# Three places instead of two for h, the product ahead of its rounding, in a fused cross-attention and quantised feed-forward kernel

## Chip, cores and metric

The kernel runs on one core of one Trainium2 chip. The metric is the device time of one execution in microseconds (us), the median of 3 runs. Times inside an execution come from a profiled one and are counted from the start of its span.

## What is computed

The input is two sequences of 1024 rows with 256 features each, and a context of 77 rows per sequence. There are two residual stages. The part that the change touches is the second one:

```python
x = x + xattn(layernorm(x), ctx, ...)        # 8 heads of 64
x = x + ffn(layernorm(x), w_gate, w_up, w_down)

def act_quant(x):                            # per row
    scale = 127.0 / clip(max(abs(x), axis=-1), EPS)
    return clip(round(x * scale), -128, 127) / scale
def weight_quant(w):                         # ternary, one scale per matrix
    scale = 1.0 / clip(mean(abs(w)), EPS)
    return clip(round(w * scale), -1, 1) / scale
def bitlinear(x, w): return act_quant(x) @ weight_quant(w).T

g = bitlinear(x, w_gate); u = bitlinear(x, w_up)   # 256 -> 1024
h = square(relu(g)) * u
return bitlinear(h, w_down)                        # 1024 -> 256
```

The quantisation of h needs the largest magnitude of each row of h, so h has to stand complete (128 rows by 1024 values of float32) before its rounding can begin.

## The kernel before

The 2048 rows are cut into 16 tiles of 128 rows, numbered 0 to 15 (LAST is 15). Every engine has its program written out by hand in its own order, and the engines are held together by counting semaphores. Nothing is scheduled by a planner. The attention of all 16 tiles comes first. From about 91 us on, the feed-forward stage follows, again tile by tile; tiles 0 and 1 go in halves (`gated_half`), tiles 2 to 15 whole.

A tile t of the feed-forward stage goes through these steps:

- TensorE multiplies the quantised, transposed x with the gate weights (`gate_up(t, u, GATE)`, L1222), transposes the x of tile t+1, multiplies with the up weights (`gate_up(t, u, UP)`, L1222), and then does the down product of tile t-5 (`down`, L1256). The gate product waits until `gated` of tile t-2 is done, since it takes over its place in PSUM.
- ScalarE computes relu of the gate product into `g_relu` (L620), copies the transposed x of the next tile (L648), squares into `g_sq` (L625), and has two small steps for other tiles: `unit_y` (L655) and `round_x` (L635). `g_sq` has one place, so the square of tile t waits until `gated` of tile t-1 has read it.
- VectorE multiplies the square by the up product in PSUM and writes h into `h_sb` (`gated`, L958), finds the largest magnitude per row (`magnitude_h`, L962), and inverts the step (`invert_step_h`, L976, a 128x1 reciprocal that writes `h_mul`).
- GpSimd (POOL) computes the step from the magnitude (`step_h`, L448), rounds h (`round_h`, L430, reads `h_sb` and `h_mul`, writes `h_rounded`), and narrows the result to bf16 (`narrow_h`, L438, writes `h_q`).
- SyncE's queue issues a transposing DMA of `h_q` (L299), after which TensorE can do the down product of the tile.
- VectorE adds the down product to x (`finish`, L984), and SyncE stores the tile (L303).

The last three tiles are transposed by TensorE instead of a DMA (L1232, L1239).

VectorE's order in a step of its loop `ff_step(t)` is: `magnitude_h(t+1)`, `finish(t-3)`, `gated(t+2)`, `invert_step_h(t+1)`. POOL's order is: `round_h(t)`, `step_h(t+1)`, `narrow_h(t)`; between them stand small steps that prepare the coefficients of the later tiles, at t = 1 to 5 (`x_muls`, `x_steps`, `x_cubes`, `later_h_units`).

`h_sb` has two places, indexed by u = t % 2, and so have `h_mul`, `h_rounded` and `h_q`. `gated(t)` waits for three counts: the square of the tile, the up product, and `hr_done >= t - 1`, that is the rounding of tile t-2, whose place it writes over. `hr_done` is incremented by `round_h`.

Of the kernel before, what the change touches and what calls it, by code (L numbers as in the profile page):

```python
# [23 lines left out]
ALU = mybir.AluOpType  # L24
ACT = mybir.ActivationFunctionType
AX_X = mybir.AxisListType.X

P = 128
# [4 lines left out]
FF = 1024  # L33
# [11 lines left out]
HF = FF // 2  # L45
# [5 lines left out]
MAGIC = float(2 ** 23 + 0x6600)  # L51
# [5 lines left out]
TAIL = CTX - P // 2  # L57
WARM_UP = 7
SLOTS = 4
FIRST_LATE = TILES - 3  # L60
LAST = TILES - 1
RING = 8
# [3 lines left out]
def build(nc, x, x_t, ctx_t, wq_t, wk, wv, wo, bo, wg_t, wu_t, wd_t, out):  # L66
    with ExitStack() as stack:
        def sb(name, shape, dt=F32):
            return stack.enter_context(nc.sbuf_tensor(name, shape, dt))

        def sem(name):
            return stack.enter_context(nc.semaphore(name))
# [61 lines left out]
        xq_t = sb("xq_t", [P, 2, KD, P], BF16)  # L134
        g_relu = sb("g_relu", [P, FF])
        g_sq = sb("g_sq", [P, FF])
        h_sb = sb("h_sb", [P, 2, FF])
        h_least = sb("h_least", [P, TILES])
        h_unit_down = sb("h_unit_down", [P, TILES])
        h_amax = sb("h_amax", [P, 2])  # L140
        h_step = sb("h_step", [P, 2])
        h_mul = sb("h_mul", [P, 2])
        y_unit = sb("y_unit", [P, TILES])
        h_rounded = sb("h_rounded", [P, 2, FF])
# [12 lines left out]
        hq_t = w_sb[:, 0:2, :].rearrange("p c n -> p (c n)").bitcast(BF16).rearrange(  # L157
            "p (s k q) -> p s k q", s=SLOTS, k=KF)

# [39 lines left out]
        relu_done, square_done, h_done = sem("relu_done"), sem("square_done"), sem("h_done")  # L199
        hamax_done, hstep_done, hmul_done = sem("hamax_done"), sem("hstep_done"), sem("hmul_done")  # L200
        yunit_done = sem("yunit_done")
        hr_done, hq_done = sem("hr_done"), sem("hq_done")
# [36 lines left out]
        GATE, UP = 0, 1  # L239

        def ff_place(t, n):

            return twin[n if t < HALVED else (2 * t + n - 2 * HALVED + 2) % 3]

        def parts_done(t, f=1):

            return 2 * t + f + 1 if t < HALVED else t + HALVED + 1
# [7 lines left out]
        def after(t, n):  # L255

            return not isinstance(t, int) or t >= n
# [5 lines left out]
        def _(sp):  # L263
# [30 lines left out]
            def transpose_h(t, n):  # L294

                sp.wait_ge(hq_done, t + 1)
                if after(t, SLOTS):
                    sp.wait_ge(down_done, t - SLOTS + 1)
                sp.dma_start_transpose(hq_t[:, n, :, :], h_q[:, n % 2, :]).then_inc(ht_in[n % 2], 16)  # L299
# [5 lines left out]
            for t in range(TILES + 3):  # L305
                if t < FIRST_LATE:
                    transpose_h(t, t % SLOTS)
                if t >= 3:
# [4 lines left out]
        def _(pool):  # L313
# [107 lines left out]
            def round_h(t, u):  # L421

                pool.wait_ge(hmul_done, t + 1)
                if t == LAST:
                    pool.wait_ge(ht_done, 1)
                elif t >= 2:
                    pool.wait_ge(hq_done, t - 1)
                pool.sem_inc(pool_waited, 1)
                n = HF if t == LAST else FF
                pool.tensor_scalar(h_rounded[:, u, 0:n], h_sb[:, u, 0:n], h_mul[:, u:u + 1], MAGIC, ALU.mult,  # L430
                                   ALU.add).then_inc(hr_done, 1)

            def narrow_h(t, u, pair):

                pool.wait_ge(hr_done, t + 1)
                if after(t, 2):
                    pool.wait_ge(ht_in[u], pair * 16)
                pool.tensor_scalar(h_q[:, u, :], h_rounded[:, u, :], 1.0, -MAGIC, ALU.mult,  # L438
                                   ALU.add).then_inc(hq_done, 1)

            def step_h(t, u):

                pool.wait_ge(hamax_done, t + 1)
                if t in (0, MIDDLE.start, TAIL_PAIR.start):
                    pool.wait_ge(least_done, (0, MIDDLE.start, TAIL_PAIR.start).index(t) + 1)
                if t >= 2:
                    pool.wait_ge(yunit_done, t - 1)
                pool.tensor_scalar(h_step[:, u:u + 1], h_amax[:, u:u + 1], h_least[:, bass.ds(t, 1)], 1.0 / QMAX,  # L448
                                   ALU.max, ALU.mult).then_inc(hstep_done, 1)
# [26 lines left out]
            for t in range(2, TILES + 2):  # L476
# [24 lines left out]
                if t == TILES:  # L501
                    later_std2(MIDDLE)
                    round_x(4, 0)
                    x_steps(MIDDLE)
                    x_cubes(MIDDLE)
                    step_h(0, 0)
                    round_h(0, 0)
                    narrow_h(0, 0, 0)
            step_h(1, 1)
            later_std2(TAIL_PAIR)  # L510
            round_h(1, 1)
            narrow_h(1, 1, 0)
            x_muls(MIDDLE)
            step_h(2, 0)
            x_steps(TAIL_PAIR)
            for t in range(2, TILES):
                round_h(t, t % 2)
                if 2 < t + 1 < LAST:
                    step_h(t + 1, (t + 1) % 2)
                if t < FIRST_LATE:  # L520
                    narrow_h(t, t % 2, t // 2)
# [10 lines left out]
        def _(act):  # L532
# [89 lines left out]
            def gate_square(t):  # L622
                act.wait_ge(relu_done, parts_done(t))
                act.wait_ge(h_done, parts_done(t - 1))
                act.activation(g_sq[:, :], g_relu[:, :], ACT.Square).then_inc(square_done, 1)  # L625
# [12 lines left out]
            def copy_ht(t):  # L638
                act.wait_ge(ht_done, t - FIRST_LATE + 1)
                act.wait_ge(down_done, t - SLOTS + 1)  # L640
                act.activation(hq_t[:, t % SLOTS, :, :].rearrange("p k q -> p (k q)"), ht_ps[t], ACT.Copy,
                               bias=-F16_ZERO).then_inc(ht_copied, 1)
# [8 lines left out]
            def unit_y(t, u):  # L651
                if t in (MIDDLE.start, TAIL_PAIR.start):
                    act.wait_ge(hunit_done, (MIDDLE.start, TAIL_PAIR.start).index(t) + 1)
                act.wait_ge(hstep_done, t + 1)
                act.activation(y_unit[:, t:t + 1], h_step[:, u:u + 1], ACT.Copy,  # L655
                               scale=h_unit_down[:, t:t + 1]).then_inc(yunit_done, 1)

            def ff_step(t, u):
                if t < HALVED:
                    copy_xqt(t + 3, 1 - u)  # L660
                if inside(t + 2):
                    gate_relu(t + 2)
                if t >= HALVED and inside(t + 3):
                    copy_xqt(t + 3, 1 - u)
                if inside(t + 2):
                    gate_square(t + 2)
                if 0 <= t <= FIRST_LATE:
                    unit_y(t, u)
                if inside(t + 5):
                    round_x(t + 5, 1 - u)  # L670
# [17 lines left out]
            for t in range(TILES):  # L688
                ff_step(t, t % 2)
            for t in range(FIRST_LATE, LAST):  # L690
                copy_ht(t)
# [6 lines left out]
        def _(dve):  # L698
# [248 lines left out]
            def gated_half(t, u, f):  # L947

                dve.wait_ge(square_done, parts_done(t, f))
                dve.tensor_tensor(h_sb[:, u, f * HF:(f + 1) * HF], ff_place(t, f)[:, HF:FF],  # L950
                                  g_sq[:, f * HF:(f + 1) * HF], ALU.mult).then_inc(h_done, 1)

            def gated(t, u):

                dve.wait_ge(square_done, parts_done(t))
                dve.wait_ge(gate_up_done, 2 * t + 2)
                dve.wait_ge(hr_done, t - 1)
                dve.tensor_tensor(h_sb[:, u, :], ff_place(t, UP)[:, :], g_sq[:, :], ALU.mult).then_inc(h_done, 1)  # L958

            def magnitude_h(t, u):  # L960
                dve.wait_ge(h_done, parts_done(t))
                dve.tensor_reduce(h_amax[:, u:u + 1], h_sb[:, u, :], AX_X, ALU.max,  # L962
                                  apply_absolute_value=True).then_inc(hamax_done, 1)

            def step_last_h():
# [67 lines left out]
            for t in range(2, LAST - 2):  # L1033
# [8 lines left out]
            invert_step_h(LAST, 1)  # L1042
            dve.wait_ge(hmul_done, TILES)
            dve.wait_ge(ht_done, 1)
            dve.tensor_scalar(h_rounded[:, 1, HF:FF], h_sb[:, 1, HF:FF], h_mul[:, 1:2], MAGIC, ALU.mult,
                              ALU.add).then_inc(hr_last, 1)
            finish(LAST - 3, 0)
            finish(LAST - 2, 1)
# [8 lines left out]
        def _(pe):  # L1057
# [184 lines left out]
            def down(t, n, pair):  # L1242
                if t >= FIRST_LATE:
                    pe.wait_ge(ht_copied, t - FIRST_LATE + 1)
                else:
                    pe.wait_ge(ht_in[n % 2], (pair + 1) * 16)
                ps = bank[6] if t in (LAST - 3, LAST - 1) else bank[7]
                if t == LAST - 3:
                    pe.wait_ge(xqt_copied, TILES)
                elif t > LAST - 3:  # L1250
                    pe.wait_ge(y_done, t - 1)
                elif t:
                    pe.wait_ge(y_done, t)
                for k in range(KF):
                    rhs = w_q[:, 4 + k // 4, (k % 4) * D:(k % 4 + 1) * D]
                    last = pe.matmul(ps[:, 0:D], hq_t[:, n, k, :], rhs, start=(k == 0), stop=(k == KF - 1))  # L1256
                last.then_inc(down_done, 1)
# [90 lines left out]
```

## Time and profile before

| | |
|---|---|
| median of 3 runs | 144.47 us (144.35 to 144.49) |
| the profiled execution's own time | 144.42 us |
| its span, first to last instruction | 142.6 us |
| granted TensorE clock | 1.00 of full speed throughout |
| TensorE matmul busy | 129.7 us (91%) |
| VectorE busy | 120.5 us (85%) |
| ScalarE busy | 120.8 us (85%) |
| POOL busy | 108.7 us (76%) |
| `gated` (L958), 14 whole tiles | 17.0 us, 1217 ns each |
| `magnitude_h` (L962), 16 tiles | 19.4 us, 1214 ns each |
| `round_h` (L430), 16 tiles | 17.6 us, 1102 ns each |
| `narrow_h` (L438), 13 tiles | 13.6 us, 1045 ns each |

Busy shares are averages over a loading phase, the attention stage, the feed-forward stage and a tail. The change lies in the feed-forward stage. An instruction's row in the timeline shows its start, its duration, and in brackets the idle time of its engine just before it with what ended it. Two instructions that follow each other on an engine overlap a little in the records: the next one starts some 0.08 us before the end of the last. What a tile costs an engine is therefore read from start to start.

### The profile page before, as it was taken

The page shows a single profiled execution, that of the slowest core. Times are in us where ns is not written, and L with a number is a line of the kernel's source. Part 1 is how long each engine was busy: PE and PEld are TensorE (multiplying, and loading weights), DVE is VectorE, ACT ScalarE, POOL GpSimd, SP SyncE. Part 2 cuts the span into 40 slices and gives each one's busy share as a digit, 9 for nine tenths or more (in the row PEclk, how much of TensorE's full clock was granted, in tenths as well). Part 3 has the DMA queues.
Part 4 walks back from the last instruction along what each step waited for, and adds up shares of the span by engine and source line. Part 5 has one row for each costly group of instructions (what it writes and reads, how often), then busy time and mean ns, then how long its engine had stood idle before and what let it go on. Part 6 is the DMA issues. An engine that isn't in the chain of part 4 may idle for free.

```text
span 142.6 us, 3141 instructions
## 1 busy us (share of the span) xinstructions
PE 129.7 (91%) x936; PEld 105.4 (74%) x942; DVE 120.5 (85%) x273; ACT 120.8 (85%) x397; POOL 108.7 (76%) x165
## 2 busy tenths in 40 slices
PE   4978999999999999999998999985899999999591
PEld 4966969979999999999998778732455565555490
DVE  0069689897897999998999958989799999999972
ACT  3029998899999999989997998699899999997550
POOL 7029215668989999999985998789999988887530
DMA  4999999900000000000000000003339775785823
GB/s 118 287 335 391 381 379 369 344 10 2 5 0 2 0 7 0 0 0 5 0 0 2 0 5 0 0 0 74 76 74 129 156 140 134 146 161 139 149 83 101
DMA packets 22065, 14.98 MB, mean 105 GB/s; under 512 B 14305, under 2 KB 20642, under 8 KB 22050
## 3 DMA queue, kind: packets, MB, share of 16 engines
q1 hardware_dynamic: 21842, 14.68, 38.1%
q10 hardware_dynamic: 208, 0.12, 0.4%
q8 instruction: 7, 0.11, 0.3%
q14 instruction: 8, 0.07, 0.1%
HBM read 9.29 MB, written 2.10 MB: 80 GB/s over the span
## 4 chain that ended last, share of the span: by engine, by line
ACT 23%; issue 19%; POOL 19%; DVE 17%; PE 11%; DMA 7%; SPq 1%; POOLq 0%; DVEq 0%
ACT expd L549 16%; DMA wv_sb<-wv 5%; POOL probs L340 3%; POOL h_rounded L430 3%; ACT h_rounded L559 3%; DMA w_sb<-h_q 3%; PE twin L1122 3%; DVE x_sb L984 2%; ACT pt_hi L538 2%; POOL w_sb L414 2%; DVE h_amax L962 2%; POOL xt_sb L367 2%; PE twin L1256 2%; DVE twin L735 2%; DVE pt_lo L755 2%
## 5 line engine op out<-in xcount | busy, mean ns | idle before, releaser
L549 ACT ACTIVATE expd<-twin,exp_bias,rstd 128x77 f32<-128x77 f32 x128 | 51.5, 456 | 1.4 <-DVE exp_bias L745 1.3
L549 ACT ACTIVATION_READ_ACCUMULATOR expd<-twin,exp_bias,rstd 128x1 f32 x128 | 31.5, 246 | 0.0
L1222 PE MATMUL twin<-w_q,xq_t 128*128 128x512 bf16 x108 | 27.1, 379 | 3.5 <-DVE h_sb L958 2.6
L340 POOL TENSOR_TENSOR probs<-expd,inv_sum 128x512 f32<-128x512 f32 x16 | 16.8, 1052 | 8.4 <-DVE inv_sum L750 8.4
L430 POOL TENSOR_SCALAR h_rounded<-h_sb,h_mul 128x1024 f32<-128x1024 f32 (+1 forms) x16 | 17.6, 1102 | 5.7 <-DVE h_mul L976 4.8
L1122 PE MATMUL twin<-bw_hi,pt_hi 128*128 128x256 f32 x80 | 20.5, 290 | 0.4 <-DVE x_sb L770 0.4
L1122 PE MATMUL twin<-bw_lo,pt_hi 128*128 128x256 f32 x80 | 19.8, 284 | 0.0
L962 DVE TENSOR_REDUCE h_amax<-h_sb 128x1 f32<-128x1024 f32 x16 | 19.4, 1214 | 0.0
L1222 PEld LDWEIGHTS twin<-w_q,xq_t 128*128 128x128 bf16 x112 | 9.4, 97 | 13.4 <-ACT xq_t L648 5.4
L958 DVE TENSOR_TENSOR h_sb<-twin,g_sq 128x1024 f32<-128x1024 f32 x14 | 17.0, 1217 | 0.8 <-POOL h_rounded L430 0.8
L1256 PE MATMUL twin<-w_q,w_sb 128*128 128x256 bf16 x120 | 15.6, 273 | 2.1 <-DMA w_sb<-h_q 1.3
L625 ACT ACTIVATE g_sq<-g_relu 128x1024 f32<-128x1024 f32 x14 | 14.8, 1057 | 1.7 <-DVE h_sb L958 1.5
L1256 PEld LDWEIGHTS twin<-w_q,w_sb 128*128 128x128 bf16 x120 | 11.5, 98 | 6.1 <-DMA w_sb<-h_q 2.5
L1094 PE MATMUL twin<-a_hi,xt_hi 128*128 128x308 f32 x64 | 15.6, 325 | 0.3 <-DVE a_lo L893 0.3
L1122 PEld LDWEIGHTS twin<-bw_hi,pt_hi 128*128 128x128 f32 x80 | 15.1, 188 | 0.9 <-issue 0.7
L755 DVE TENSOR_TENSOR pt_lo<-twin,pt_hi 128x384 fp32r<-128x384 f32 (+1 forms) x32 | 14.1, 482 | 1.3 <-ACT pt_hi L538 1.3
L1122 PEld LDWEIGHTS twin<-bw_lo,pt_hi 128*128 128x128 f32 x80 | 15.2, 190 | 0.1
L735 DVE TENSOR_REDUCE twin<-twin 128x4 f32<-128x308 f32 x32 | 13.8, 477 | 1.2 <-PE twin L1094 1.2
L1094 PE MATMUL twin<-a_lo,xt_hi 128*128 128x308 f32 x64 | 14.2, 303 | 0.0
L620 ACT ACTIVATE g_relu<-twin 128x1024 f32<-128x1024 f32 x14 | 14.1, 1005 | 0.0
L538 ACT ACTIVATE pt_hi<-twin 128x384 fp32r<-128x384 f32 (+1 forms) x32 | 12.6, 458 | 1.4 <-PE twin L1107 1.1
L438 POOL TENSOR_SCALAR h_q<-h_rounded 128x1024 bf16<-128x1024 f32 x13 | 13.6, 1045 | 0.2
(129 smaller groups left out, 305.7 us busy)
## 6 DMA issues: line engine op xcount, KB each, us to landing
xt_sb<-x_t SPq DMA_DIRECT2D x4, 512.0 KB, 10.3
x_sb<-x SPq DMA_DIRECT2D x8, 256.0 KB, 8.7
out<-x_sb SPq DMA_DIRECT2D x16, 128.0 KB, 2.3
w_sb<-wg_t SPq DMA_DIRECT2D x1, 1024.0 KB, 10.4
w_sb<-wu_t SPq DMA_DIRECT2D x1, 1024.0 KB, 14.1
w_sb<-wd_t SPq DMA_DIRECT2D x1, 1024.0 KB, 15.4
wq_sb<-wq_t SPq DMA_DIRECT2D x1, 512.0 KB, 5.6
wo_sb<-wo SPq DMA_DIRECT2D x1, 512.0 KB
```

The lines of the kernel that those rows point to most:

```text
L340: pool.tensor_tensor(probs[:, u, 0:HC * P].rearrange("p (h j) -> p h j", h=H), expd[:, u, :].rearrange("p (h j) -> p h j", h=H)[:, :, 0:P ...
L430: pool.tensor_scalar(h_rounded[:, u, 0:n], h_sb[:, u, 0:n], h_mul[:, u:u + 1], MAGIC, ALU.mult, ALU.add).then_inc(hr_done, 1)
L538: act.activation(pt_hi[:, PT_CUT[n], :], pt_ps[n].rearrange("p (k q) -> p k q", q=P), ACT.Copy).then_inc(pt_hi_done, 1)
L549: last = act.activation(expd[:, u, h * CTX:(h + 1) * CTX], ps[:, col:col + CTX], ACT.Exp, bias=exp_bias[:, u, h:h + 1], scale=rstd[:, bass ...
L735: last = dve.tensor_reduce(neg_max[u][:, n * H // 2:(n + 1) * H // 2], bank[2 * u + n][:, 0:HALF].rearrange("p (h j) -> p h j", j=CTX), AX ...
L755: dve.tensor_tensor(pt_lo[:, PT_CUT[n], :], pt_ps[n].rearrange("p (k q) -> p k q", q=P), pt_hi[:, PT_CUT[n], :].bitcast(F32), ALU.subtract ...
L958: dve.tensor_tensor(h_sb[:, u, :], ff_place(t, UP)[:, :], g_sq[:, :], ALU.mult).then_inc(h_done, 1)
L962: dve.tensor_reduce(h_amax[:, u:u + 1], h_sb[:, u, :], AX_X, ALU.max, apply_absolute_value=True).then_inc(hamax_done, 1)
L1094: last = pe.matmul(bank[2 * u + s][:, 0:HALF], left[:, t % RING, k, :], right[:, u, k, s * HALF:(s + 1) * HALF], start=(n == 0), stop=(n = ...
L1122: last = pe.matmul(bank[7][:, 0:D], left[:, k, :], right[:, u, k, :], start=(n == 0), stop=(n == 3 * PT - 1))
L1222: last = pe.matmul(ff_place(t, kind)[:, f * HF:(f + 1) * HF], xq_t[:, u, k, :], w_q[:, 2 * kind + k, f * HF:(f + 1) * HF], start=(k == 0), ...
L1256: last = pe.matmul(ps[:, 0:D], hq_t[:, n, k, :], rhs, start=(k == 0), stop=(k == KF - 1))
```

## The change

`h_sb` gets a third place. Tile t uses place t % 3, and `gated(t)` waits for the rounding of tile t-3 in place of tile t-2: `hr_done >= t - 2`, from tile 3 on; tile 2 has no such wait any more. The readers of `h_sb` (`magnitude_h`, `round_h` and the half of the last tile that VectorE rounds) follow to the new place. The other buffers keep their two places. So `invert_step_h(t)` still waits for the rounding of tile t-2, because it writes `h_mul`. On every engine the instructions stand in the same order as before, and of every tile from the third on `gated` waits on the same three semaphores, one of them for a smaller count. The array takes 12 KB instead of 8 KB in each partition, and what is allocated behind it moves up by 4 KB.

```diff
+H_PLACES = 3
...
-        h_sb = sb("h_sb", [P, 2, FF])
+        h_sb = sb("h_sb", [P, H_PLACES, FF])
...
-                pool.tensor_scalar(h_rounded[:, u, 0:n], h_sb[:, u, 0:n], h_mul[:, u:u + 1], MAGIC, ALU.mult,
+                pool.tensor_scalar(h_rounded[:, u, 0:n], h_sb[:, t % H_PLACES, 0:n], h_mul[:, u:u + 1], MAGIC, ALU.mult,
...
             def gated(t, u):
 
                 dve.wait_ge(square_done, parts_done(t))
                 dve.wait_ge(gate_up_done, 2 * t + 2)
-                dve.wait_ge(hr_done, t - 1)
-                dve.tensor_tensor(h_sb[:, u, :], ff_place(t, UP)[:, :], g_sq[:, :], ALU.mult).then_inc(h_done, 1)
+                if after(t, H_PLACES):
+                    dve.wait_ge(hr_done, t - H_PLACES + 1)
+                dve.tensor_tensor(h_sb[:, t % H_PLACES, :], ff_place(t, UP)[:, :], g_sq[:, :], ALU.mult).then_inc(h_done, 1)
...
-                dve.tensor_reduce(h_amax[:, u:u + 1], h_sb[:, u, :], AX_X, ALU.max,
+                dve.tensor_reduce(h_amax[:, u:u + 1], h_sb[:, t % H_PLACES, :], AX_X, ALU.max,
```

## Rows read from the trace of the kernel before

**Rows 1.** The chain that ended last, its end: start, duration, step.

```profile
131.38 3.68 DMA w_sb<-h_q
135.11 1.05 PE twin L1256 x8
```

**Rows 2.** Busy time of each engine in two stretches of the feed-forward stage.

```profile
105.00:109.50 4.50, 4.30 (x29) 2.60 (x29) 4.50 (x10) 4.42 (x9) 4.26 (x9) 1.00 0.79 97
109.50:131.00 21.50, 21.19 (x136) 12.29 (x138) 21.50 (x31) 21.09 (x37) 19.18 (x26) 1.00 0.70 148
```

**Rows 3.** Who waited for whom, 98 to 143 us: total, times, longest.

```profile
DVE h_sb L958 <- POOL h_rounded L430: 0.8, 2, 0.5
```

**Rows 4.** VectorE's timeline, tiles 3 to 5, then 8 to 10.

```profile
98.94 1.23 DVE L958 TENSOR_TENSOR h_sb<-twin,g_sq 128x1024 f32<-128x1024 f32 x1 [0.23 <-POOL h_rounded L430]
100.42 0.16 DVE L976 RECIPROCAL h_mul<-h_step 128x1 f32<-128x1 f32 x1 [0.26 <-POOL h_step L448]
100.50 1.20 DVE L962 TENSOR_REDUCE h_amax<-h_sb 128x1 f32<-128x1024 f32 x1
102.22 1.23 DVE L958 TENSOR_TENSOR h_sb<-twin,g_sq 128x1024 f32<-128x1024 f32 x1 [0.53 <-POOL h_rounded L430]
...
104.62 0.48 DVE L984 SCALAR_TENSOR_TENSOR x_sb<-twin,y_unit,x_sb 128x256 f32<-128x256 f32 x1
105.03 1.22 DVE L958 TENSOR_TENSOR h_sb<-twin,g_sq 128x1024 f32<-128x1024 f32 x1
...
113.10 0.48 DVE L984 SCALAR_TENSOR_TENSOR x_sb<-twin,y_unit,x_sb 128x256 f32<-128x256 f32 x1
113.56 1.23 DVE L958 TENSOR_TENSOR h_sb<-twin,g_sq 128x1024 f32<-128x1024 f32 x1
...
116.34 1.22 DVE L958 TENSOR_TENSOR h_sb<-twin,g_sq 128x1024 f32<-128x1024 f32 x1
117.48 0.15 DVE L976 RECIPROCAL h_mul<-h_step 128x1 f32<-128x1 f32 x1
117.59 1.22 DVE L962 TENSOR_REDUCE h_amax<-h_sb 128x1 f32<-128x1024 f32 x1
118.73 0.47 DVE L984 SCALAR_TENSOR_TENSOR x_sb<-twin,y_unit,x_sb 128x256 f32<-128x256 f32 x1
119.12 1.22 DVE L958 TENSOR_TENSOR h_sb<-twin,g_sq 128x1024 f32<-128x1024 f32 x1
```

**Rows 5.** POOL's timeline, tiles 2 to 6: steps, roundings, one narrowing.

```profile
100.08 0.31 POOL L448 TENSOR_SCALAR h_step<-h_amax,h_least 128x1 f32<-128x1 f32 x1
...
100.97 1.12 POOL L430 TENSOR_SCALAR h_rounded<-h_sb,h_mul 128x1024 f32<-128x1024 f32 x1
102.07 0.29 POOL L448 TENSOR_SCALAR h_step<-h_amax,h_least 128x1 f32<-128x1 f32 x1
102.33 1.04 POOL L438 TENSOR_SCALAR h_q<-h_rounded 128x1024 bf16<-128x1024 f32 x1
...
104.87 0.30 POOL L448 TENSOR_SCALAR h_step<-h_amax,h_least 128x1 f32<-128x1 f32 x1
...
109.45 1.12 POOL L430 TENSOR_SCALAR h_rounded<-h_sb,h_mul 128x1024 f32<-128x1024 f32 x1 [0.24 <-DVE h_mul L976]
...
112.31 1.12 POOL L430 TENSOR_SCALAR h_rounded<-h_sb,h_mul 128x1024 f32<-128x1024 f32 x1
```

**Rows 6.** ScalarE's timeline, the squares of tiles 4 and 5.

```profile
100.26 1.06 ACT L625 ACTIVATE g_sq<-g_relu 128x1024 f32<-128x1024 f32 x1 [0.16 <-DVE h_sb L958]
...
103.54 1.06 ACT L625 ACTIVATE g_sq<-g_relu 128x1024 f32<-128x1024 f32 x1 [0.47 <-DVE h_sb L958]
```

**Rows 7.** VectorE and POOL, each rounding half of the last tile.

```profile
136.43 0.48 DVE L1045 TENSOR_SCALAR h_rounded<-h_sb,h_mul 128x512 f32<-128x512 f32 x1
...
136.62 0.85 POOL L430 TENSOR_SCALAR h_rounded<-h_sb,h_mul 128x512 f32<-128x512 f32 x1 [0.78 <-PE twin L1232]
```

**Rows 8.** The transposing DMAs of h, 13 of them.

```profile
DMA to landing us min/median/max: 3.0/3.1/4.0
```

More of the change, by code:

```diff
@@ L949, in gated_half @@
                 dve.wait_ge(square_done, parts_done(t, f))
-                dve.tensor_tensor(h_sb[:, u, f * HF:(f + 1) * HF], ff_place(t, f)[:, HF:FF],
+                dve.tensor_tensor(h_sb[:, t % H_PLACES, f * HF:(f + 1) * HF], ff_place(t, f)[:, HF:FF],
                                   g_sq[:, f * HF:(f + 1) * HF], ALU.mult).then_inc(h_done, 1)
@@ L1044, in _ @@
             dve.wait_ge(ht_done, 1)
-            dve.tensor_scalar(h_rounded[:, 1, HF:FF], h_sb[:, 1, HF:FF], h_mul[:, 1:2], MAGIC, ALU.mult,
+            dve.tensor_scalar(h_rounded[:, 1, HF:FF], h_sb[:, LAST % H_PLACES, HF:FF], h_mul[:, 1:2], MAGIC, ALU.mult,
                               ALU.add).then_inc(hr_last, 1)
```

## Prediction, made before the changed kernel ran

> **What bounds the kernel now.** I read four views: the chain that ended last, then the busy time by stretch, then the waits of the feed-forward stage, then the timelines of VectorE, POOL and ScalarE side by side.
>
> The chain shows that the end hangs on this stage: the DMA that transposes h of tile 12 runs from 131.38 for 3.68 us, and the down products that end the kernel start when it lands [rows 1]. That DMA is issued after the rounding and narrowing of tile 12, which wait for VectorE's reciprocal. The busy times tell who sets the pace until then. From 105 to 109.5 and from 109.5 to 131 VectorE is busy for the whole stretch (4.50 of 4.50, 21.50 of 21.50 us), while ScalarE and TensorE are close behind and POOL has 2.3 us to spare in the second stretch [rows 2]. So if VectorE reaches 105 us earlier, the end comes earlier too, as long as no other engine gets in the way. Behind 105 us there is no open idle time on VectorE left to remove.
>
> The waits show what the old condition costs in the open: `gated` stood twice for a rounding, 0.8 us in all, 0.5 the longest [rows 3]. These are tiles 3 and 4, at 98.94 (0.23 us) and 102.22 (0.53 us) [rows 4].
>
> A full VectorE tile is 2.78 us, start of `gated` to start of `gated` (116.34 to 119.12). Its parts, also from start to start: `gated` 1.14, the reciprocal 0.11, `magnitude_h` 1.14, `finish` 0.39 [rows 4]. These are what I step with below.
>
> **The change part by part.** No instruction is added or taken out. The one edit with a price is that `gated(t)` no longer waits for the rounding of tile t-2. I go through the tiles.
>
> Tile 3: the wait of 0.23 us goes. But two instructions later VectorE meets the reciprocal of tile 2, which starts at 100.42 because POOL's `h_step` runs from 100.08 for 0.31 us [rows 4, 5]. POOL does that step behind its own queue (the narrowing of tile 1, coefficients of later tiles), which the change does not touch. So the 0.23 us come back as a longer wait there, about 0.5 instead of 0.26. Term: 0 us. If POOL were not late here, it would be worth its 0.23 us.
>
> Tile 4: `magnitude_h` of tile 3 starts at 100.50 as before. `gated` of tile 4 can start 1.13 us behind it, at 101.63, instead of 102.22 [rows 4]. The next conditions: its square started at 100.26 after a wait of 0.16 us for `gated` of tile 3 [rows 6], and even if that start stayed, it ends at 101.32. The rounding that it now waits for is that of tile 1, older than the one at 100.97. Term: 102.22 - 101.63 = 0.59 us. That is a little more than the 0.53 us of idle shown, since an instruction that waits doesn't overlap its predecessor's end.
>
> Is it given back on POOL? The reciprocal of tile 3 would start 1.14 us behind, at 102.77. It needs `h_step` of tile 3, which starts at 102.07 and takes 0.29 us: it ends at 102.36, and for tile 2 the reciprocal started 0.03 us behind that end (100.39 to 100.42) [rows 4, 5]. 0.3 to 0.4 us to spare.
>
> Tile 5: reciprocal at 102.77, magnitude of tile 4 at 102.88, `finish` of tile 0 at 104.02, `gated` at 104.41 instead of 105.03. Gain 0.62 us; the 0.03 us more are the step from `finish` to `gated`, 0.41 us there (104.62 to 105.03) against 0.39 in a later tile, and rounding. Its square waited 0.47 us for `gated` of tile 4 and started at 103.54 [rows 6]; that wait ends 0.59 us earlier, but ScalarE is then nearly out of slack, because 0.47 of idle is less than 0.59. I take the square to start at 103.0 (0.09 us behind the end of `gated` of tile 4 as in the rows: 102.22 + 1.23 to 103.54), at most at 103.1 if ScalarE is late; with its 1.06 us it ends at 104.1, 0.3 us before it is needed. `h_step` of tile 4 ends at 105.17 [rows 5], the reciprocal of tile 4 comes at 105.55. 0.3 us to spare again.
>
> Tiles 6 and 7: VectorE is full there [rows 2], nothing more is won or lost. They start 0.62 us earlier.
>
> Tile 8: from `finish` at 113.10 to `gated` at 113.56 are 0.46 us in place of 0.39 [rows 4]. The rounding of tile 6 ended at 112.31 + 1.12 = 113.43 [rows 5], and 0.13 us later `gated` of tile 8 started, so this is the old wait, too short to be listed. It goes: 0.07 us. POOL itself stays behind its queue until the rounding of tile 5. There it waited 0.24 us for the reciprocal (109.45) [rows 5]; with the reciprocal 0.62 us earlier it starts at 109.21, and the rounding of tile 6 at 112.07. `h_step` of tile 7 follows 1.10 us later and ends at 113.46; the reciprocal of tile 7 wants it at about 112.87 + 1.14 = 114.01. Enough.
>
> Tiles 9 to 14: VectorE's own 2.78 us, as before. POOL has caught up; its tile is 1.10 + 0.26 + 1.04 = 2.40 us [rows 5]. ScalarE's busy 21.09 us of 21.50 give a spare of 2%, so nothing in VectorE's way. No gain and no loss per tile. The wait for a rounding and the pace of VectorE are equal here: the old wait costs nothing, as each rounding follows a reciprocal by a fixed distance and VectorE needs the same time for the rest.
>
> The sum is 0.59 + 0.03 + 0.07 = 0.69 us at tile 8. It is carried to the end if the tail moves as one piece. Everything in it hangs on VectorE's reciprocals: the transposing DMA of tile 12 by way of POOL, the roundings of tiles 13 to 15 too. Only the DMA's duration is free: 3.68 us on the chain, 3.0 to 4.0 over all [rows 1, 8]. A landing at 3.0 brings almost nothing, since the rounding of tile 14, which TensorE wants next, hangs on VectorE's pace and not on this DMA; one at 4.0 takes back 0.32 us.
>
> The profiled execution took 144.42 us, 0.05 below the median of the runs. By it the new time is 143.73, by the median 143.78. I predict 143.8 us.
>
> The earlier `gated` of tiles 4 to 8 now runs beside the last 0.2 to 0.5 us of a rounding that reads `h_sb`; before, the two never met. For tile 4 that is 101.63 to 102.09. The trace shows a neighbour of this: `gated` at 102.22 for 1.23 us beside the narrowing at 102.33 for 1.04 us, neither longer than elsewhere [rows 4, 5]. It also shows a pair that does collide: POOL's rounding of half a tile took 0.85 us beside VectorE's rounding of the other half, where half of 1.12 us is 0.56 [rows 5, 7]; POOL seems to have stood until VectorE was done. The row says that what collides is the form with all operands in SBUF, and `gated` reads one operand from PSUM. I price it at 0.
>
> The Trainium skill ("SBUF — State Buffer", section "SBUF: two separate sides") states that VectorE and GpSimd share a port pair by an exclusive lock, which VectorE takes in a 2-port mode, or when both inputs are in SBUF, against a GpSimd instruction that reads SBUF. By that, `gated` takes no lock and the sum stands; read as a rule for any two that read SBUF, it would give the lock rival below. The rows agree with its narrow form.
>
> **The rivals.** *Nothing is left (within 0.2%, that is 0.29 us, about what a measurement of this kernel can tell from no change).* POOL runs behind its own queue until the rounding of tile 5, and VectorE's earlier work only waits for it at another place: at a reciprocal for `h_step`, as tile 2 shows. It would need `h_step` of tiles 3 and 4 to be 0.3 us later than the rows say, and then costs all beyond that. At full strength 144.47. For it: tile 3's gain goes just this way. Against it: the two margins of 0.3 us. The same result comes if `gated` cannot run beside the rounding and starts when that ends, as before.
>
> *Part is left.* The DMA of tile 12 lands later, up to 4.0 us, or ScalarE, short of slack, delays a square of tiles 5 to 7 by 0.1 to 0.3 us. 144.0 to 144.2.
>
> *Slower: the lock.* If `gated`, starting beside a rounding, kept POOL's next instruction off until its own end, POOL's `h_step` at 102.07 would come at 101.63 + 1.23 = 102.86, 0.79 us later, and so in each tile. POOL's tile would be 2.40 + 0.79 = 3.19 us against VectorE's 2.78, and POOL the bound: 0.41 us a tile, for 9 tiles less the 0.69 won, +3.0 us, 147.5. It decides from 0.38 + 0.08 us of blocking a tile on. Against it stand the unlengthened rows of `gated` beside narrowing; and as soon as POOL and VectorE are in step again the two no longer meet.
>
> *More is left.* The gain in tile 3 is kept after all, or the tail gets shorter: 0.9 us, 143.55.
>
> **How the numbers follow.** Forecast 0.68 (143.6 to 144.0), nothing left 0.16, part left 0.08, slower 0.04, more 0.04. The range for 8 in 10 leaves out the ends on both sides: 143.55 to 144.2. Faster by over 0.2%: 0.68 + 0.08 + 0.04 = 0.80. Within: 0.16. Slower: 0.04.
>
> **What would show it.** In the profile after, `gated` of tile 4 starts near 101.6 with no wait for L430, tile 5 near 104.4, tile 8 near 112.9, tile 14 (before: four tiles of 2.78 us behind tile 10's 119.12, at 130.24) near 129.55. The reciprocal of tile 2 stays at 100.42 with some 0.5 us of idle for `h_step`. POOL's rounding of tile 2 stays at 100.97; that of tile 5 is at 109.2 with little or no wait. The down product of tile 12 starts near 134.4. Durations of `gated` and L430 stay at 1.22 and 1.12 us. The prediction is wrong if a wait of VectorE for `h_step` or for the square appears at tiles 4 to 8, if these durations grow, or if the DMA of tile 12 takes longer than 3.7 us.

## The result, and the profile after

The changed kernel took 143.59 us (median of 4 runs, 143.41 to 143.89), the kernel before 144.45 us (4 runs, 144.35 to 144.49). The ratio is 0.9934, with a 95% interval of 0.9914 to 0.9953. That is faster, clear of noise, by 0.86 us where 0.69 was worked out. The forecast was 143.8 us, the range 143.55 to 144.2. The median of the four runs lies just inside that range, but by the ratio, against the 144.45 us beside it, the time is 143.50 us, 0.05 below its lower end. Timed again with 9 runs against 26 runs of the kernel before, on another occasion, the ratio was 0.9951 (0.9933 to 0.9969), and a third time, against 11 runs, 0.9946 (0.9928 to 0.9965). The worked-out 0.69 us of 144.4 are a ratio of 0.9952, and all three intervals contain it. In the later comparisons some executions of most kernels took about 2 us longer than the rest: the medians given below contain them, the ratios leave them out, except for one time of 145.69 us with four places and one of 145.57 us with the old wait back from tile 9, which make those two ratios larger.

The profiled execution took 143.89 us (span 142.1), 0.53 less than the one of before. This is less than 0.69, because its feed-forward stage began later: `gated` of tile 2 starts at 95.84, in the kernel before at 95.72. The difference is there from the first microseconds on: TensorE's products with `wv_sb`, which wait for the DMA of that tensor, start at 8.52 instead of 8.37. What the change does must therefore be measured inside the stage, from one instruction to another.

VectorE's timeline of the changed kernel, tiles 3 to 5 and 8 (start, duration; in brackets the idle time before it):

```profile
98.75 1.22 DVE L960 TENSOR_TENSOR h_sb<-twin,g_sq 128x1024 f32<-128x1024 f32 x1
100.58 0.16 DVE L978 RECIPROCAL h_mul<-h_step 128x1 f32<-128x1 f32 x1 [0.60 <-POOL h_step L449]
100.66 1.20 DVE L964 TENSOR_REDUCE h_amax<-h_sb 128x1 f32<-128x1024 f32 x1
101.77 1.22 DVE L960 TENSOR_TENSOR h_sb<-twin,g_sq 128x1024 f32<-128x1024 f32 x1
...
104.55 1.22 DVE L960 TENSOR_TENSOR h_sb<-twin,g_sq 128x1024 f32<-128x1024 f32 x1
...
112.61 0.48 DVE L986 SCALAR_TENSOR_TENSOR x_sb<-twin,y_unit,x_sb 128x256 f32<-128x256 f32 x1
113.00 1.22 DVE L960 TENSOR_TENSOR h_sb<-twin,g_sq 128x1024 f32<-128x1024 f32 x1
```

Both waits for L430 (L431 now) are gone [rows 4]. The wait of 0.26 us for POOL's step, at the reciprocal of tile 2, has become 0.60 us: that is where the gain of tile 3 went. `gated` of tile 4 follows `magnitude_h` by 1.11 us instead of 1.72, and from `finish` to `gated` of tile 8 are 0.39 us instead of 0.46. No duration has grown, neither VectorE's 1.22 nor POOL's 1.12 us below, though the two instructions now lie side by side (101.77 against the rounding from 101.13 to 102.25). Nor is POOL's next instruction kept off: the step of tile 3 starts at 102.22, 1.09 us behind the start of the rounding (1.10 before), while `gated` runs until 102.99.

POOL's timeline, the rounding of tile 2 with the step behind it, the roundings of tiles 5, 6 and 7, and the first that waits again, that of tile 8:

```profile
101.13 1.12 POOL L431 TENSOR_SCALAR h_rounded<-h_sb,h_mul 128x1024 f32<-128x1024 f32 x1
102.22 0.29 POOL L449 TENSOR_SCALAR h_step<-h_amax,h_least 128x1 f32<-128x1 f32 x1
...
109.34 1.12 POOL L431 TENSOR_SCALAR h_rounded<-h_sb,h_mul 128x1024 f32<-128x1024 f32 x1
...
112.20 1.12 POOL L431 TENSOR_SCALAR h_rounded<-h_sb,h_mul 128x1024 f32<-128x1024 f32 x1
...
114.56 1.12 POOL L431 TENSOR_SCALAR h_rounded<-h_sb,h_mul 128x1024 f32<-128x1024 f32 x1
...
117.29 1.12 POOL L431 TENSOR_SCALAR h_rounded<-h_sb,h_mul 128x1024 f32<-128x1024 f32 x1 [0.34 <-DVE h_mul L978]
```

POOL keeps its own pace until tile 7. The wait of 0.24 us for the reciprocal of tile 5 [rows 5] is gone, and only from tile 8 on does POOL wait for VectorE again. The chain's end has the same shape as before, a little over half a microsecond earlier [rows 1]:

```profile
130.82 3.71 DMA w_sb<-h_q
134.57 1.05 PE twin L1258 x8
```

The busy times by stretch show how little room the others have. Behind the length of the stretch come the busy times of TensorE, of its weight loads, of VectorE, of ScalarE and of POOL. TensorE's column is full too, but the ends of its products are modelled, and VectorE's timeline shows no wait for it here:

```profile
105.00:109.50 4.50, 4.50 (x31) 2.61 (x30) 4.50 (x9) 4.42 (x8) 4.50 (x10) 1.00 0.66 138
109.50:131.00 21.50, 21.50 (x140) 12.31 (x138) 21.45 (x32) 20.59 (x38) 19.40 (x26) 1.00 0.67 148
```

### The profile page after: what moved, and what is told of

Read it like the earlier page. It is cut to its first block, busy times and chain, and to the rows that moved or that the text cites. A ratio compares the mean times of both kernels' runs of the same rounds, so it can differ in the third digit from the quotient of the medians.

```text
span 142.1 us, 3147 instructions
## 1 busy us (share of the span) xinstructions
PE 131.0 (92%) x942; PEld 106.0 (75%) x942; DVE 120.3 (85%) x273; ACT 120.6 (85%) x397; POOL 108.7 (76%) x165
## 4 chain that ended last, share of the span: by engine, by line
ACT 27%; PE 20%; DVE 17%; POOL 14%; issue 11%; DMA 7%; SPq 1%; DVEq 0%; POOLq 0%; ACTq 0%
ACT expd L550 16%; DVE h_sb L960 6%; DMA wv_sb<-wv 5%; PE twin L1224 5%; PE twin L1258 4%; PE twin L1124 4%; POOL probs L341 3%; ACT h_rounded L560 3%; DMA w_sb<-h_q 3%; POOL w_sb L415 2%; ACT g_relu L621 2%; ACT pt_hi L539 2%; PE twin L1205 2%; DVE twin L736 2%; POOL w_q L420 1%
## 5 line engine op out<-in xcount | busy, mean ns | idle before, releaser
L1224 PE MATMUL twin<-w_q,xq_t 128*128 128x512 bf16 x112 | 28.0, 380 | 2.4 <-ACT xq_t L649 1.1
L431 POOL TENSOR_SCALAR h_rounded<-h_sb,h_mul 128x1024 f32<-128x1024 f32 (+1 forms) x16 | 17.6, 1102 | 5.0 <-DVE h_mul L978 4.9
```

What stands on the lines that cost most here:

```text
L431: pool.tensor_scalar(h_rounded[:, u, 0:n], h_sb[:, t % H_PLACES, 0:n], h_mul[:, u:u + 1], MAGIC, ALU.mult, ALU.add).then_inc(hr_done, 1)
L1224: last = pe.matmul(ff_place(t, kind)[:, f * HF:(f + 1) * HF], xq_t[:, u, k, :], w_q[:, 2 * kind + k, f * HF:(f + 1) * HF], start=(k == 0), ...
```

## The experiments

The measure for most of them is a stretch inside the profiled execution, free of what happens while the weights are loaded: from the start of `gated` of tile 2 to that of tiles 4, 5, 8 and 14, and to the last `finish` of tile 15. All are read from VectorE's timelines, in us:

| kernel | to 4 | to 5 | to 8 | to 14 | to the end |
|---|---|---|---|---|---|
| before | 6.50 | 9.31 | 17.84 | 34.51 | 44.06 |
| changed | 5.93 | 8.71 | 17.16 | 33.83 | 43.40 |
| changed, again | 5.93 | 8.71 | 17.16 | 33.82 | 43.38 |
| changed, beside e10 | 5.94 | 8.71 | 17.17 | 33.83 | 43.40 |
| three places, old wait | 6.55 | 9.36 | 17.90 | 34.58 | 44.14 |
| relaxed for tile 3 only | 6.50 | 9.31 | 17.84 | 34.50 | 44.12 |
| relaxed for tiles 3 and 4 | 5.93 | 9.36 | 17.90 | 34.57 | 44.13 |
| relaxed to tile 8 | 5.94 | 8.72 | 17.17 | 33.93 | 43.50 |
| four places | 5.94 | 8.72 | 17.17 | 33.83 | 43.45 |
| two places, early step | 6.41 | 9.21 | 17.96 | 34.64 | 44.19 |
| three places, early step | 5.36 | 8.17 | 16.83 | 33.52 | 43.32 |
| the same, again | 5.36 | 8.16 | 16.64 | 33.30 | 42.87 |

Three profiles of the changed kernel agree within 0.02 us in each column. The stretch "to 8" fell by 0.68 us. The kernels in which nothing is gained agree less well: from tile 2 to tile 14 they take 34.50 or 34.51 us (before, and relaxed for tile 3 only) or 34.57 or 34.58 us (relaxed for tiles 3 and 4, and three places with the old wait). In the first two POOL's rounding of tile 1 starts 1.97 and 1.96 us behind `gated` of tile 2, in the other two 2.00 us, and in the changed kernel 2.00 us as well. So the one profile of the kernel before gives a gain of 0.68 us, the one with the old wait and three places 0.75 us; the stage fixes the gain to some 0.07 us, not to 0.02.

**The changed kernel again.** No edit.

> The changed kernel unchanged, timed in more rounds. Its first four times lay in two groups, 143.41 and 143.42 against 143.77 and 143.89, and its profiled execution (143.89) entered the feed-forward stage 0.15 us later than the kernel before and then gained 0.69 us there. Theory A (the gain is the 0.69 us of the walk through the tiles, the rest is the spread of the loading phase): ratio 0.995 to 0.996, and in the profile 33.83 us from the start of the product of tile 2 to that of tile 14, as in the first profile of it, where the kernel before has 34.51. Rival B (something else gives another 0.2 us): ratio 0.9935 or less.

Measured: 143.70 us (9 runs, 143.26 upward), ratio 0.9951 (0.9933 to 0.9969), 33.82 us to tile 14. Theory A holds, and B's 0.9935 lies just inside the interval's lower end, but the stage leaves no place for another 0.2 us. This profile entered the stage at 95.51, the first one at 95.84.

**Three places, the old wait.**

```diff
-                if after(t, H_PLACES):
-                    dve.wait_ge(hr_done, t - H_PLACES + 1)
+                dve.wait_ge(hr_done, t - 1)
```

> Three places for h, used in turn, but the product waits for the rounding of the tile two back, as before. Theory A: 144.45 us, ratio 1.000, and 34.51 us from the product of tile 2 to that of tile 14. Rival B (the place of the buffers in SBUF, or the way they rotate, gives a part): ratio 0.998 or less, at an unchanged stage.

Measured: 144.39 us, ratio 1.0006 (0.9989 to 1.0022), 34.58 us. Rival B is out: the room in SBUF and the turning places give nothing; it is the wait. The waits for L430 are both back (0.27 and 0.53 us).

**The wait relaxed for tile 3 only.**

```diff
-                    dve.wait_ge(hr_done, t - H_PLACES + 1)
+                    dve.wait_ge(hr_done, t - 2 if t == 3 else t - 1)
```

> Three places; only the product of tile 3 waits for the older rounding. Theory A: the product of tile 3 starts 0.2 to 0.3 us earlier, the reciprocal of tile 2 does not (it waits some 0.6 us for POOL's step), and the product of tile 4 waits 0.53 us for the rounding as before: 34.5 us from tile 2 to tile 14, no gain. Rival: a gain of up to 0.2 us.

Measured: one time, 144.51 us, and 34.50 us. VectorE's timeline:

```profile
98.65 1.22 DVE L960 TENSOR_TENSOR h_sb<-twin,g_sq 128x1024 f32<-128x1024 f32 x1
100.44 0.17 DVE L978 RECIPROCAL h_mul<-h_step 128x1 f32<-128x1 f32 x1 [0.57 <-POOL h_step L449]
...
102.24 1.22 DVE L960 TENSOR_TENSOR h_sb<-twin,g_sq 128x1024 f32<-128x1024 f32 x1 [0.53 <-PE twin L1224]
```

`gated` of tile 3 is early (2.91 us behind tile 2, before 3.22), the reciprocal is not, and nothing is won. (The second bracket names TensorE, but the rounding of tile 2 ends at 102.11, and `gated` of tile 4 starts 0.13 us later.)

**The wait relaxed for tiles 3 and 4.**

```diff
-                    dve.wait_ge(hr_done, t - H_PLACES + 1)
+                    dve.wait_ge(hr_done, t - 2 if t <= 4 else t - 1)
```

> Three places; only the products of tiles 3 and 4 wait for the older rounding, all from tile 5 on wait as before. Theory A says that the gain is made at tile 4 (0.59 us) and that later roundings are only just in the way. POOL's roundings of tiles 3, 4 and 6 are set by its own queue and don't come earlier (ends near 104.9, 107.8 and 113.2 to 113.4), so the old wait would hold tile 5 at 105.03, as before: the whole gain is lost again there, 144.4 us, ratio 0.999 to 1.000, with a new open wait of about 0.6 us for the rounding at tile 5. Rival C (once tile 4 has come early, the old wait costs nothing later, as the steady pace suggests): 143.85 us, ratio 0.996.

Measured: 144.35 us, ratio 1.001 (0.9995 to 1.0026). Tile 4 is as early as in the changed kernel (5.93 us), and tile 5 as late as in the kernel with the old wait throughout (9.36 us). VectorE first, then POOL's rounding of tile 3 from its own timeline:

```profile
104.89 1.23 DVE L960 TENSOR_TENSOR h_sb<-twin,g_sq 128x1024 f32<-128x1024 f32 x1 [0.56 <-PE twin L1224]
```
```profile
103.63 1.12 POOL L431 TENSOR_SCALAR h_rounded<-h_sb,h_mul 128x1024 f32<-128x1024 f32 x1
```

The bracket names TensorE, but its up product of tile 5 had ended at 101.99. The rounding ends at 103.63 + 1.12 = 104.75, and 0.14 us later `gated` starts, at the distance seen wherever this wait is the last one. So the wait is what was expected, under another name. Rival C is out: what tile 4 gains is lost again if tile 5 waits as before. The prediction didn't speak of this at tile 5, and it is easily missed: in the kernel before, the bracket of tile 5 shows no wait for a rounding. Yet the rounding of tile 3 ended there at 104.90, 0.13 us ahead of `gated` at 105.03, so that the condition was met with nothing to spare:

```profile
103.78 1.12 POOL L430 TENSOR_SCALAR h_rounded<-h_sb,h_mul 128x1024 f32<-128x1024 f32 x1
```

For tiles 6 to 8 no run puts the old wait back one by one. The rows of the changed kernel give an estimate: with the 0.13 us behind the rounding's end, the old wait would let tile 6 start at 108.06 instead of 107.45, tile 7 at 110.59 instead of 110.23, and tile 8 at 113.45 instead of 113.00.

**The old wait back from tile 9 on.**

```diff
-                    dve.wait_ge(hr_done, t - H_PLACES + 1)
+                    dve.wait_ge(hr_done, t - 2 if t <= 8 else t - 1)
```

> Three places; the old wait comes back from tile 9 on. Theory A: POOL catches up between tile 5 and tile 8, so behind that the old wait is only just met, as in the steady stretch of the kernel before: at most 0.03 us are lost at tile 9 (rounding of tile 7 ends 0.13 us ahead of 115.81 where the product now starts at 115.78), 33.86 us, ratio 0.995. Rival (the newer rounding is in the way in every tile, which two places would show as a slower pace): each of the six tiles from 9 to 14 loses some hundredths, 34.0 us or more, ratio 0.997.

Measured: 143.96 us, ratio 0.9970 (0.9941 to 1.0000), 33.93 us to tile 14. From tile 8 to tile 9 are 2.86 us instead of 2.78, then each tile is 2.77 to 2.79 again. The rows of VectorE and of POOL:

```profile
114.56 1.12 POOL L431 TENSOR_SCALAR h_rounded<-h_sb,h_mul 128x1024 f32<-128x1024 f32 x1
...
115.81 1.23 DVE L960 TENSOR_TENSOR h_sb<-twin,g_sq 128x1024 f32<-128x1024 f32 x1
```

The rounding of tile 7 ends at 115.68, `gated` of tile 9 starts 0.13 us later. The loss at tile 9 is 0.08 us; I had expected 0.03, since I took the rounding of tile 7 from the changed kernel's first profile, where it starts 18.72 us behind `gated` of tile 2 (114.56 against 95.84); here it is 18.78 (114.56 against 95.78). It is paid once and not in each tile, as theory A says. The third place is needed for tiles 4 to 8 (tiles 4 and 5 by experiment, 6 to 8 by the estimate above), and for 0.1 us at tile 9. The timed ratio doesn't tell the theories apart: it equals the rival's 0.997, but its interval is wide and the time of 145.57 us is in it; without that time the means give 0.9953. The stage decides, though its 33.93 us lie between the 33.86 and the 34.0 that were expected: the loss is all at tile 9.

**Four places.**

```diff
-H_PLACES = 3
+H_PLACES = 4
```

> Four places for h instead of three. Theory A: no product waits for a rounding with three, so the fourth adds nothing: 33.83 us from tile 2 to tile 14, ratio 0.995. Rival: some hidden part of the wait is left with three, ratio 0.993 and under 33.8 us.

Measured: 143.97 us, ratio 0.9975 (0.9952 to 0.9999), 33.83 us. The stage is that of three places in every column but the last (43.45 instead of 43.38 to 43.40). The ratio came out higher than for three because the time of 145.69 us is in it; without that time the means give 0.9958. The stage gives no reason for a difference, and none is claimed.

**POOL's step of tile 2 ahead of its narrowing of tile 1, with two places.** The edit is the same as in the next one, on the kernel before.

> The same early step of tile 2 in the kernel before, with its two places. Theory A: the product of tile 4 waits for the rounding of tile 2, which POOL starts at the same moment whatever comes first, so nothing is gained: 34.5 us, ratio 1.000. Rival (the late step alone was the trouble, and the third place is not needed for it): 34.2 us or less, ratio 0.998.

Measured: 144.50 us, ratio 0.9994 (0.9981 to 1.0008), 34.64 us. VectorE no longer waits for a step, but 0.68 us for the rounding of tile 2:

```profile
102.16 1.23 DVE L958 TENSOR_TENSOR h_sb<-twin,g_sq 128x1024 f32<-128x1024 f32 x1 [0.68 <-POOL h_rounded L430]
...
113.71 1.23 DVE L958 TENSOR_TENSOR h_sb<-twin,g_sq 128x1024 f32<-128x1024 f32 x1 [0.20 <-POOL h_rounded L430]
```

Some 0.1 us are in fact gained up to tile 5 (9.21 against 9.31), and lost at tile 8, which waits in the open for the rounding of tile 6. That rounding starts 16.71 us behind `gated` of tile 2 instead of 16.59, since POOL's narrowing of tile 5 had waited 0.18 us for the transposing DMA of tile 3, which took 4.67 us to land. Without that DMA some 0.06 us might be left, by an estimate from these rows (17.96 less 0.18, against 17.84). The rival's 34.2 us are out.

**The same with three places.**

```diff
-            narrow_h(1, 1, 0)
-            x_muls(MIDDLE)
-            step_h(2, 0)
+            step_h(2, 0)
+            narrow_h(1, 1, 0)
+            x_muls(MIDDLE)
```

> The changed kernel, and POOL computes the step of tile 2 ahead of the narrowing of tile 1 instead of behind it and x_muls. Theory A: the 0.6 us that the reciprocal of tile 2 waits for that step are the next thing in the way; with the step early the product of tile 4 is held by its square (about 0.5 us earlier than in the changed kernel), the reciprocal of tile 3 then waits 0.15 us for POOL, and some 0.32 us are left: 33.5 us from the product of tile 2 to that of tile 14, ratio 0.993. Rival B (TensorE or ScalarE, both nearly full, take it back): 33.8 us, ratio 0.995.

Measured: 143.52 us, ratio 0.9938 (0.9921 to 0.9956), 33.52 us to tile 14, but 43.32 to the end, only 0.08 less than the changed kernel. Two rows of the waits of the feed-forward stage from 105 to 109 us show something new:

```profile
PE twin L1258 <- DMA w_sb<-h_q: 0.6, 1, 0.6
POOL h_q L439 <- DMA w_sb<-h_q: 0.4, 1, 0.4
```

One of the transposing DMAs took 4.9 us to land; in the changed kernel's profile the longest took 3.7. TensorE did the down product of tile 2 0.62 us late and was busy without a gap from there on, at 2.71 us a tile (its down products start at 110.58, 113.29, 116.00). VectorE needs 2.78, so TensorE caught up by only 0.07 us a tile, and at tile 15 it was still behind: from tile 14 to tile 15 are 3.24 us instead of 2.98.

> The kernel with the early step of tile 2 once more. Its first profile had 33.52 us from tile 2 to tile 14, as worked out, but then gave 0.26 us back at tile 15; the transposing DMA of one early tile had landed after 4.9 us instead of 3.1, POOL and TensorE had waited for it, and TensorE ran without a gap at 2.71 us a tile and had not caught up by tile 15. Theory D (that landing is part of this order: a narrowing and so a transfer come at another distance): again a landing over 4.5 us, again about 3.24 us from tile 14 to tile 15. Rival E (a chance of one execution): landings to 4.0 us, 2.98 us from tile 14 to tile 15, and the whole 0.3 us kept.

Measured: 143.72 us, ratio 0.9943 (0.9925 to 0.9961), 33.30 us to tile 14 and 42.87 to the end. The DMAs' row of this profile:

```profile
DMA to landing us min/median/max: 3.0/3.1/3.7
```

Tile 14 to tile 15 took 2.98 us. With all landings within 3.7 us the early step keeps 0.53 us, more than the 0.32 worked out. So the 33.52 us of the first profile, which matched the working, did so by luck: tile 4 comes 0.57 us earlier instead of 0.5, the reciprocal of tile 3 waits hardly at all (0.02 us are lost from tile 4 to tile 5, 0.15 expected), and the late landing took most of the difference back at tile 7 (2.96 us from tile 6 to tile 7 instead of 2.78). The second profile speaks for rival E, a chance of one execution, and against D, but these are two executions only. Kernels with another order had profiles with landings of 4.3 us (relaxed for tiles 3 and 4) and 4.7 us (two places, early step) too. What makes one transfer late stays open.

> The changed kernel beside it on the same chip, against the same runs of the kernel before: ratio 0.995, 33.83 us from tile 2 to tile 14, 2.98 us from tile 14 to tile 15.

Measured, without an edit: 143.94 us, ratio 0.9946 (0.9928 to 0.9965), the stage as in the table. The profiled execution took 145.57 us and reached the stage late (`gated` of tile 2 at 97.53 instead of 95.51). The 2.0 us were lost in the loading phase: TensorE's 16 products with `wk_sb` took 4.47 us from first to last instead of 2.92 in the second profile of the changed kernel, and the first 8 with `wv_sb` 1.81 instead of 1.32. Why is not shown. From 15 us on the two profiles run at one distance, 1.96 to 2.05 us. Beside it on the same chip the early step has a median of 143.72 us, but without the times above 145 us the medians are 143.67 us with the early step and 143.66 us without it, and the intervals of the two ratios overlap almost wholly. By whole times it isn't told apart from the changed kernel; by the stage it is 0.08 to 0.53 us better in two profiles.

## Why the prediction was right in its mechanism and wrong in its range

The mechanism and the worked-out term were right. Term by term, in the stage:

- Tile 3, 0 us: confirmed. The reciprocal's wait grew from 0.26 to 0.60 us (about 0.5 expected), and relaxing tile 3 alone gave 34.50 against 34.51 us.
- Tile 4, 0.59 us: 0.57 from tile 2 to tile 4.
- Tile 5, another 0.03 us: 8.71 against 9.31, 0.60 in all. The prediction put these hundredths down to the step between `finish` and `gated`. The old wait was the likelier cause, since its rounding had ended 0.13 us before. The experiment on tiles 3 and 4 adds what the step didn't say: if only these are released, the whole gain goes back at tile 5.
- Tile 8, another 0.07 us: 17.16 against 17.84, 0.68 in all.
- Tiles 9 to 14, nothing: 33.83 against 34.51, still 0.68.
- The tail as one piece: 0.66 at the end. The DMA on the chain took 3.71 us (3.68 before).
- The margins of 0.3 us of POOL's steps at tiles 3 and 4 held; no wait of VectorE for `h_step` or for a square appeared at tiles 4 to 8.
- The lock: `gated` and the rounding lay side by side in tiles 4 to 8 and kept 1.22 and 1.12 us, and POOL's step behind the rounding was not put off. The rival of 147.5 us is out. That three places with the old wait gave 34.58 us rules out the buffers' room and turning as a cause.

What failed is the last step, how the range came out of the numbers: the measured 143.50 us lie 0.05 below it. Its lower end, 143.55 us, held only the rival "more is left"; the scatter of whole times was put at nothing there. I took it from the three runs of the kernel before (0.14 us wide), although the prediction itself says that a measurement of this kernel can tell about 0.29 us. What the runs showed in its place: in the second comparison the times of the kernel before lay between 143.89 and 144.69 us, 0.8 us wide, even without the long ones, and those of the changed kernel between 143.26 and 143.82. The ratio of the first comparison has an interval of 0.0020 to either side, 0.28 us. The range should have reached about that much lower for this alone.

That the first comparison came out at 0.86 us, 0.17 above the working, is most likely such a draw of the scatter: the two later ones gave 0.9951 and 0.9946, 0.9952 being the working, and no stretch of the stage holds another 0.17 us. Up to 0.07 us of it may belong to the change, by the 0.75 us that the stage gives against three places with the old wait. The rest is argued and not shown for the four runs themselves, since only one of them has a profile. The scatter that the profiles show lies almost wholly ahead of the stage: all but the one of 145.57 us entered it between 95.36 and 95.84 us, whatever the kernel. Followed back, the first profile of the changed kernel is 0.45 us behind its second one at 9 us and 0.31 to 0.34 us behind it all through the stage, and the DMA of `wv_sb` took 6.82 us in the first, 6.67 in the kernel before and 6.44 in the second. So in these three profiles a DMA of the loading phase makes a good part of the scatter; for the others it was not followed back.

## What to carry to other kernels

A wait that shows as idle time in two tiles may hide behind it conditions that are met with no time to spare in tiles that follow, here 5 to 8. Relaxing it only where it showed gained nothing, and adding a place released them all. Look at what comes next in the same queue: the first of the two visible waits was worth nothing, since two instructions later the same engine met a result of POOL that was late for a reason of its own, and the second was worth all of it. When the worked-out gain is half a per cent, measure it from one instruction to another inside the profile: three profiles agreed to 0.02 us there and kernels with the old wait to 0.08, where whole times scattered over 0.5 us and more. And let the range of a forecast hold the scatter of the measurement as well as the unknown costs.

## What the runs showed of the hardware

- A semaphore wait that is the last to be met cost 0.13 to 0.14 us from the end of POOL's rounding to the start of VectorE's product (104.75 to 104.89, 115.68 to 115.81), and the profile twice named TensorE as the releaser where the rounding was it.
- A VectorE product with one input in PSUM and one in SBUF, beside a POOL instruction that reads SBUF, lengthened neither (1.22 and 1.12 us in each of five tiles), and POOL's next instruction started no later (1.09 us behind the start of the rounding, 1.10 before).
- The transposing DMAs of 128 x 1024 bf16 landed after 3.1 us in the median, in every profile, but the longest of 13 was between 3.7 and 4.9 us from one execution to another. One of 4.9 us, at tile 2, was still felt at tile 15, since TensorE had only 0.07 us a tile to catch up with.
